# Spreading the weight casts of a fused Mamba-like and FFN layer over other slots and units, each as one row

**Profile.** How to read it: one execution, slowest core, us unless ns; L and a number is a source line. 1 busy time by engine, 2 the same in 40 slices (tenths; PEclk the granted TensorE clock), 3 DMA queues, 4 the chain that set the end, 5 groups by cost and what they waited for, 6 DMA issues and landing times.

```text
span 3402.8 us, 45347 instructions; the slowest of 8 cores (3361.5 to 3402.8 us)
## 1 busy us (share of the span) xinstructions
PE 3191.6 (94%) x14452; PEld 1417.7 (42%) x14452; DVE 2469.3 (73%) x3324; ACT 1021.6 (30%) x1102; POOL 346.9 (10%) x527
## 2 busy tenths in 40 slices
PE   5988999999999999798899999999999999999996
PEld 2433444444444444343344434444444444444442
DVE  4677888555999994356677976777788877767775
ACT  2755665114666651022111110112321111101123
POOL 3001100000000001001010112101200000120010
PEclk8999999999999999899999999999999999999998
DMA  9669994679688659989997998744733552372253
GB/s 146 118 123 128 141 116 118 119 126 193 136 156 176 122 148 122 124 213 122 138 196 228 178 157 241 186 112 142 247 135 132 200 190 87 108 255 85 91 201 124
DMA packets 169088, 517.01 MB, mean 152 GB/s; under 512 B 13582, under 2 KB 54798, under 8 KB 138140
## 3 DMA queue, kind: packets, MB, share of 16 engines
q0 software_dynamic: 81312, 315.65, 52.0%
q1 hardware_dynamic: 87548, 198.47, 17.7%
HBM read 573.79 MB, written 142.65 MB: 211 GB/s over the span
## 4 chain that ended last, share of the span: by engine, by line
PE 60%; DVE 20%; DMA 10%; issue 6%; ACT 2%; DVEq 1%; another core or an unknown queue 1%; POOL 1%; ACTq 0%; SPq 0%; POOLq 0%
PE pp L943 39%; PE pp L873 9%; PE pp L760 9%; DVE cbuf L1307 5%; DMA wr<-w8s 3%; DVE drv L1338 3%; DMA slab<-wout 2%; DMA lxs<-jq 2%; DVE drv L1343 2%; DVE drv L1334 2%; DMA row<-sts 1%; DVE stage L1355 1%; DMA ln<-x 0%; ACT sqb L1229 0%
## 5 line engine op out<-in xcount | busy, mean ns | idle before, releaser
L760 PE MATMUL pp<-ln,slab 128*128 128x512 bf16 x4032 | 894.3, 382 | 25.9 <-DVE vb L1284 12.5
L760 PEld LDWEIGHTS pp<-ln,slab 128*128 128x128 bf16 x4032 | 396.3, 99 | 513.9 <-issue 49.9
L943 PE MATMUL pp<-XA,W 128*128 128x512 bf16 x1536 | 372.7, 387 | 38.1 <-DVE tb L1658 38.0
L943 PE MATMUL pp<-XA,wr 128*128 128x512 bf16 x1536 | 365.6, 381 | 2.8 <-ACT gq L1237 2.8
L1204 ACT ACTIVATE tb<-pp 128x512 f32<-128x512 f32 x144 | 85.5, 594 | 855.8 <-PE pp L943 852.4
L1307 DVE SCALAR_TENSOR_TENSOR cbuf<-pp,chanv_s,cbuf 128x1021 f32<-128x1021 f32 (+2 forms) x192 | 245.8, 1280 | 91.3 <-ACT cbuf L1129 77.9
L943 PEld LDWEIGHTS pp<-XA,W 128*128 128x128 bf16 x1536 | 148.6, 99 | 236.1 <-issue 71.6
L943 PEld LDWEIGHTS pp<-XA,wr 128*128 128x128 bf16 x1536 | 151.2, 99 | 188.2 <-issue 10.5
L398 POOL DMA_DIRECT2D wr<-w8s x144 | 78.5, 545 | 1398.2 <-PE pp L943 1315.2
L1576 DVE TENSOR_TENSOR W<-wr 128x2048 bf16<-128x2048 bf16 x144 | 175.4, 1218 | 33.2 <-DMA wr<-w8s 33.2
L943 PE MATMUL pp<-XB,wr 128*128 128x512 bf16 x768 | 184.6, 382 | 10.1 <-DVE XB L1729 10.1
(11 more groups left out here) (203 smaller groups left out, 4222.2 us busy)
## 6 DMA issues: line engine op xcount, KB each, us to landing
wr<-w8s POOLq DMA_DIRECT2D x144, 1024.0 KB, 5.8
w8s<-wf POOLq DMA_DIRECT2D x72, 512.0 KB, 21.4
slab<-win POOLq DMA_DIRECT2D x64, 512.0 KB, 11.2
slab<-wgt POOLq DMA_DIRECT2D x64, 512.0 KB, 13.8
slab<-wout POOLq DMA_DIRECT2D x32, 1024.0 KB, 17.0
parts<-pbuf SPq DMA_DIRECT2D x32, 1024.0 KB, 7.6
rbuf<-parts SPq DMA_DIRECT2D x64, 512.0 KB, 5.8
cxs<-stage SPq DMA_DIRECT2D x16, 896.0 KB, 6.2
```

Source lines behind the costliest of these rows:

```text
L760: last = t.matmul(pp[pj][:, s * HW:(s + 1) * HW], slab[:, col + k * 128:col + (k + 1) * 128], bk(ln1, 2 * k + s), start=(k == 0), stop=(k ...
L943: last = t.matmul(bnk, wt[:, col + k * 128:col + (k + 1) * 128], block(p, k), start=(start and k == 0), stop=(stop and k == 7), skip_group ...
```

**Timings so far.**

| what | before |
|---|---|
| median of 3 runs | 3387.14 us (3386.03 to 3388.92) |
| profiled execution's own time | 3404.32 us |
| its span, slowest core (core 4) | 3402.8 us |
| spans of the cores | 3361.5 to 3402.8 us |
| TensorE busy | 3191.6 us (94%), 14452 matmuls |
| VectorE busy | 2469.3 us (73%) |
| GpSimd's queue | 315.65 MB, 52.0% of 16 DMA engines' span |
| casts in 1300 to 1400 us (2nd output projection), issue to landing | median 54.4 us |
| casts in 1480 to 1560 and 1560 to 1640 us (first FFN units) | median 30.4 and 37.9 us |
| casts in 1900 to 2000 us | median 15.9 us |
| casts in 2050 to 2200 us | median 9.9 us |

**Task.**

```python
# per core: x is [2048 positions, 2048 features]; INNER 4096, FI 6144
def attn(h):                       # h = layernorm(x)
    proj = h @ in_proj_w.T         # 2048 -> 4096
    gate = sigmoid(h @ gate_proj_w.T)
    conv = silu(causal_conv4(proj))
    dt = softplus(per_head_dot(conv, dt_w) + dt_b)
    s_t = exp(dt * A) * s_{t-1} + dt * Bp * conv      # scan over positions
    return ((Cp * s + Dp * conv) * gate) @ out_proj_w.T
def ffn(h):                        # weights rounded to fp8 (e4m3) and back
    g = silu((h @ q8(gate_w)) * gate_scale)
    u = (h @ q8(up_w)) * up_scale
    return ((g * u) @ q8(down_w)) * down_scale
x = x + layernorm(attn(layernorm(x)))
x = x + layernorm(ffn(layernorm(x)))
```

**Modification.** The casts are issued at other places. Casts 0 to 11 follow slots 7, 9, ... 29; casts 12 to 19 follow slots 35, 38, ... 56; none is issued in the second output projection. Units 0 to 15 then issue one each, every fourth of them (1, 5, 9, 13) one more, and units 8, 10, 12, 14 one more; units 17, 19, 21, 23 issue one each. Before, it was one after each of slots 9 to 24, two in each of four double units, two in each of units 0 to 7 and one in each of units 8 to 15. From unit 24 on nothing changes. The access pattern of a cast, a set of 256 rows of 2048 elements in interleaved order, becomes one row of 524288 elements. The sums of x for the fourth quarter, and what follows from them, move one slot later, and `STAT_END` goes from 7 to 8.

```diff
-STAT_END = 7
+STAT_END = 8
+STAT_SLOT = {3: 16, 4: 20, 6: 24, 7: 28}
+CAST_SLOT = {n: i for i, n in enumerate(list(range(7, 31, 2)) + list(range(NC + 3, NC + 27, 3)))}
+PRE = len(CAST_SLOT)
...
         def whole(dst, i, n):
-            return bass.AP(dst.tensor, i * n, [[2048, n // 4096], [n // 2, 2], [1, 2048]])
+            return bass.AP(dst.tensor, i * n, [[1, 1], [1, n]])
...
-                    if h == 0 and 9 <= cc < 25:
-                        cast8(cc - 9, 0)
+                    if n in CAST_SLOT:
+                        cast8(CAST_SLOT[n], 0)
...
-                    if h == 1 and 1 <= q < 5:
-                        cast8(14 + 2 * q, 0)
-                        cast8(15 + 2 * q, 0)
...
-                        g.wait_ge(q_c8[0], 16 * 24)
+                        g.wait_ge(q_c8[0], 16 * PRE)
...
-                    for at_unit, j, cnt in ((24, 1, 16), (40, 2, 8), (48, 3, 16), (64, 3, 24)):
+                    for at_unit, j, cnt in ((20, 1, 20), (40, 2, 8), (48, 3, 16), (64, 3, 24)):
...
-                if n < 8:
-                    cast8(24 + 2 * n, 1)
-                    cast8(25 + 2 * n, 1)
-                if 8 <= n < 16:
-                    cast8(32 + n, 2)
+                if n < 16:
+                    cast8(PRE + n, 1)
+                if n % 4 == 1 and n < 16:
+                    cast8(PRE + 16 + n // 4, 1)
+                if 8 <= n < 16 and n % 2 == 0:
+                    cast8(40 + (n - 8) // 2, 2)
+                if 16 <= n < 24 and n % 2 == 1:
+                    cast8(44 + (n - 16) // 2, 2)
...
-                    stat = {3: 16, 4: 20, 5: 24, 6: 28}
+                    stat = STAT_SLOT
...
-                    if n in (4, 6):
-                        load_act_set(s, nc, LN_EXP)
-                        math1(n // 2)
+                    if n in (5, 8):
+                        math1(n // 4 + 1)
...
-                    if 5 <= n < 9:
-                        norm_tiles((n - 1) // 2, 2 * ((n - 1) % 2), 2 * ((n - 1) % 2) + 2)
+                    if n in (6, 7):
+                        norm_tiles(2, 2 * n - 12, 2 * n - 10)
+                    if n in (9, 10):
+                        norm_tiles(3, 2 * n - 18, 2 * n - 16)
...
-                    if n in (4, 6):
-                        stat_math(n // 2)
+                    if n in (4, 7):
+                        stat_math(2 if n == 4 else 3)
```

More of the change, by code:

```diff
@@ L589, in slots @@
                         store_quad(h, s // 2 - 1)
-                    if h == 0 and s == 5:
+                    if h == 0 and s == 6:
                         store_rows1(2)
@@ L593, in slots @@
                             store_ln1(2, c)
-                    if h == 0 and s == 6:
+                    if h == 0 and s == 7:
                         for c in range(2, 4):
@@ L597, in slots @@
                         store_rows1(3)
-                    if h == 0 and s in (7, 8):
-                        for c in range(2 * s - 14, 2 * s - 12):
+                    if h == 0 and s in (9, 10):
+                        for c in range(2 * s - 18, 2 * s - 16):
                             store_ln1(3, c)
```

**Estimate beforehand.** TensorE was taken to bound the kernel, with the DMA queue causing its losses around the casts. Gains of 25 + 18 + 6 = 49 us, less 10, gave 39 us: 3348 us forecast, range 3315 to 3380.

**Effect.** The edit saved 1.1% of the run time.

The changed kernel takes 3347.7 us (median of 3 runs, 3345.45 to 3358.34) against 3387.14 us. The ratio is 0.9891, with a 95% interval of 0.9858 to 0.9925. The profiled execution itself took 3345.45 us, its span is 3343.9 us. Its slowest core is core 5, with TensorE busy 3174.7 us (95%) and the cores between 3334.1 and 3343.9 us. On these chips some executions run slower on one or both groups of four cores, at a lower granted clock (down to 0.81, against 0.98), and the ratios leave them out.

A forecast was written before the change was run, and what follows sets the result against it.

The forecast's parts named there:

- the second output projection: Second output projection: without its eight casts it runs at 465 matmuls per 100 us, giving back about 25 us.
- the second input projection: Second input projection: takes eight casts at a DMA share near 0.8 and should hide them.
- the lower clock after an idle stretch: TensorE around the casts: after idle stretches the granted clock is below 1.00, which costs as much again.
- The FFN units: Units 0 to 15: 1.25 casts a unit almost fit, part of the loss moves to units 8 to 15; 18 us back.
- The first slots: First slots: casts go from one a slot to one in two, counted as 6 us gained.
- The sums a slot later: Fourth quarter's sums of x, moved one slot later: counted as zero.
- One row for each cast: Access pattern of all casts, one row each: counted as zero.
- The feared other side: One-row casts in long pieces stall units 0 to 15 and second input projection; about 3420 us; slower given 0.08.
- other waits in general: Whole kernel: 10 us taken off the summed gain for other waits that then end last.

**Why the prediction was right in its total and wrong in several of its steps.**

**The main cause is the second output projection, and it was named.** Ratios below are to the kernel before, measured beside each kernel; the whole change measured 0.9891 [0.9858, 0.9925]. The eight casts that stood beside this stage held up the loads of its weight blocks: these landed after a median of 30.4 us, VectorE waited 70.8 us for them, and TensorE idled 31.3 us for ScalarE's copies, which waited for VectorE's sums. After the change they land after 13.5 us, the wait is gone, and the stage takes 172.8 us instead of 208.2 us. With those eight casts moved to the second input projection and nothing else changed, the kernel ran at a ratio of 0.9861 [0.981, 0.9913] and this stage took 173.0 us. The second input projection, where the casts went, took 451.8 us against 451.4 us: by themselves they are hidden there, as predicted. In the changed kernel and four runs made from it this stage took 452.7 to 462.3 us, so not always for nothing. And the casts came one in 43 us there in place of one in 13 us: how much the place does and how much the thinner rate was not separated.

**The gain of this stage was set too low, 25 us for 35 us.** It was estimated from one slow stretch of 100 us; the idle time of the whole stage, 31.3 us, was at hand and nearer. Beside that, the prediction said that the lower clock after an idle stretch costs as much again as the idle time. At 1400 to 1500 us 358 matmuls at 215 ns need 77.0 us and kept TensorE busy 82.4 us, so 5.4 us are the clock and 17.6 us are idle time, at a mean granted clock of 0.90: a third as much again, and by the same sum about half as much at 1600 to 1700 us (9.3 and 16.6 us). The 23 us for the stretch already held both parts, so the sum wasn't wrong for it. In the changed kernel the stretch from 1300 to 1400 us holds 466 matmuls at 1.00 and nothing is lost. The Trainium skill, "TensorE: Matmul & The Clock Gate", section "What's actually happening", says that the clock has only two levels, 1.2 and 2.4 GHz. By that, as an estimate, a mean of 0.90 is a fifth of the stretch at the lower level; the trace was read only for its mean here, which does not contradict it.

**The FFN units were the step that failed worst.** The prediction counted 18 us back there, since it expected 1.25 casts a unit almost to fit and part of the loss to move to units 8 to 15; in fact units 0 to 23 lose 21 us. Units 0 to 7, with 10 casts in place of 16, give back 12.6 us, and units 8 to 15 bear 14 casts in place of 8 in the same 115 us. But units 16 to 23 go from 102.2 to 136.9 us. The prediction left their four casts out of the sum and looked for no loss behind unit 15. These units are the first down projection, which stores 1 MB of partial sums each, while the residual jobs (they add the first part's output to x and store it) run too. With those four casts moved on to units 24 to 33 the stage took 122.6 us, so they make about 14 of the 35 us, but units 24 to 39 then took 47 us more and the whole was about as slow as the kernel before (3389.64 and 3400.88 us, beside 3387.37 to 3406.92 us). The rest is there without any cast in these units; in that run the late weight loads before them were still there, 33.1 us the longest, so the backlog of the 14 casts is the likely source, but no run removed it with all else equal. With one cast in every unit from 0 to 51, so no surplus in units 8 to 15 but eight casts in units 16 to 23 in place of four, these took 149.6 us, and the second down projection (units 40 to 47), now with casts too, 133.5 us against 102.3 us; the ratio was 0.9966 [0.9945, 0.9987]. A smoother rate is no cure where the stage has traffic of its own.

**The first slots were set too low.** For the casts going from every slot to every second, 6 us were counted; the stage from slot 12 to slot 31 gained 18 us. With the first twelve casts put back to one a slot it took 301.1 us against 271.9 us: 29 us. The wait that does it is VectorE's for a store of the scan's results (33.2 us, once), behind which TensorE waits 26.7 us; the instruction that issues the store took 39.8 us in place of 0.4 us. In the kernel before, this store showed on the slowest core only as one wait of 19.2 us of VectorE, and TensorE idled 9.2 us.

**The sums a slot later were counted as zero; they are a real but smaller cause.** In the kernel before, TensorE waited 12.5 us at slot 7 for the fourth quarter's statistics. With only this changed, slots 2 to 8 took 100.2 us instead of 122.1 us, but at the old rate of casts slots 12 to 31 gave 10 us back, and the whole ran at 0.9968 [0.9945, 0.999]. The 22 us are kept in the changed kernel, where the rate is halved: the two parts together gave 37.5 us from slot 2 to slot 31 (21.9 less 2.5 plus 18.1).

**One row for each cast is worth nothing that can be measured, as predicted.** With the old pattern the ratio was 0.9869 [0.9832, 0.9906], against 0.9891 [0.9858, 0.9925], measured apart; its median core took 10 us more in the profile, so some us either way stay open. The feared other side, long pieces that hold up the loads, didn't happen: a row goes as 224 packets fewer a cast, and the casts landed after 14.5 us in one row and 15.7 us in the old pattern in the same stretch. The Trainium skill, "DMA: Bandwidth & Descriptors", section "Why a DMA increments its semaphore by 16 and not by 1", says that software can split a contiguous row of one dimension so that all 16 engines share it. The trace agrees as far as it goes: a cast as one row lands as quickly as one of 256 rows. Which engines carried it was not read.

So the total (39 us forecast, 39.4 us measured) was right by luck, through errors that cancel: too little for the output projection (10 us), the first slots (12 us) and the sums (22 us), and 10 us taken off for other waits in general, against 39 us too much for the units. That makes 54 us; less 2.5 us in slots 8 to 12 and small losses elsewhere it is the 49 us by which the profiled executions differ. The kernel before ran 17 us above its median in its profile, for which no cause was sought.

**What to carry to other kernels.**

A background transfer should stand in the stage whose own transfers leave room, and thinly: here the second input projection hid eight casts at one in 43 us almost for nothing, while at one in 13 us they cost 35 us beside the loads of output weights, and in the first input projection going from one a slot to one in two gave 29 us. How deep the weight buffers are (five slots, two double units) may matter too; no run changed it. Before casts are moved, list for each stage what else it moves (stores of partial sums, residual jobs), since moving four casts by a few units gave 14 us in one place and cost 47 us in another. And a wait removed early can be given back later: try a part alone and with its neighbour before it is called worthless.

**What was not expected of the hardware.**

Stores that cost TensorE nothing when they land early are what the casts delayed to its cost. In the first down projection a store of 1 MB of partial sums landed in a median of 6.7 us in the kernel before and 7.1 us with the four casts of this stage moved away from the changed kernel, and in 12.2 us in the changed kernel, with a cast in every second unit, at most 19.8 us. A late store isn't always late under way: with one cast a slot in the first slots, the instruction that issues the store of the scan's results took 30 to 41 us on the eight cores, against 0.4 us, and the store then landed in 8 to 10 us. What held the instruction was not traced. In the down projection GpSimd, whose queue issues the weight loads in order, waited up to 38.0 us for a residual job's store to land. Waits of the changed kernel, units 16 to 24 (1655 to 1800 us):

```profile
ACT pbuf L1213 <- DMA parts<-pbuf: 68.9, 6, 18.7
...
POOL jx L411 <- DMA x2s<-jx: 60.1, 4, 38.0
...
PE pp L946 <- DVE tb L1662: 32.1, 5, 16.9
DVE jq L1457 <- DMA lxs<-jq: 29.9, 2, 20.4
```

TensorE's own 32.1 us are named after VectorE, but behind VectorE, ScalarE and GpSimd stand three kinds of stores. The chain that ended last holds three steps of the partial sums' store (46.4 us together); which of the three kinds ends last on a given unit was not told apart.
